# Sum pass of a graph-attention router: eight edge tiles a step, values in three bf16 parts

**Profiler page.** One profiled execution on the slowest core, in us unless ns is written; L12 is line 12 of the kernel. 1 busy time (PEld: TensorE's weight loads), 2 busy tenths in 40 slices (PEclk: granted clock), 3 DMA queues, 4 the chain that ended last, 5 costly groups with the idle time before them and its releaser, 6 DMA issues. The chain is left out here.

```text
span 10107.9 us, 171154 instructions
## 1 busy us (share of the span) xinstructions
PE 6327.0 (63%) x35336; PEld 4954.6 (49%) x35337; DVE 6084.1 (60%) x17911; ACT 1087.5 (11%) x4224; POOL 4711.4 (47%) x4704
## 2 busy tenths in 40 slices
PE   6979473655665655455665566454555436886997
PEld 3545252355555554245555455333333325776886
DVE  7778357466666665566666666645666556666232
ACT  0000131100000000100000000011111110000221
POOL 2323000477777777077777777506777651000000
PEclk7555697566666666566666666655555555555998
DMA  0000100344444445244444444502222683111000
GB/s 13 3 10 3 35 2 7 92 124 125 124 125 124 126 125 116 39 121 125 124 125 125 125 126 125 85 1 38 37 36 37 29 27 36 41 41 49 1 0 25
DMA packets 437052, 675.45 MB, mean 67 GB/s; under 512 B 95575, under 2 KB 328286, under 8 KB 436962
## 3 DMA queue, kind: packets, MB, share of 16 engines
q0 software_dynamic: 202560, 454.19, 23.0%
q1 hardware_dynamic: 233538, 219.73, 7.0%
q10 hardware_dynamic: 864, 0.39, 0.0%
HBM read 649.62 MB, written 24.36 MB: 67 GB/s over the span
## 5 line engine op out<-in xcount | busy, mean ns | idle before, releaser
L632 POOL DMA_INDIRECT att_kv_e<-kv,att_stage x3336 | 3338.6, 1001 | 2111.6 <-ACT att_stage L603 1102.7
L802 PE MATMUL att_ps_sum<-att_vals,att_hot 128*125 128x136 f32 x6672 | 1505.5, 392 | 1667.1 <-DVE att_vals L852 1667.0
L802 PEld LDWEIGHTS att_ps_sum<-att_vals,att_hot 128*125 128x125 f32 x6672 | 1273.7, 274 | 1872.3 <-issue 1849.6
L632 POOL DMA_INDIRECT max_rows<-rows,max_stage x1128 | 1066.1, 945 | 820.0 <-ACT max_stage L603 492.8
L790 PE MATMUL att_ps_q<-qs,att_hot_t 125*128 x10008 | 1251.7, 294 | 154.5 <-issue 124.8
L828 DVE TENSOR_TENSOR att_prod<-att_ps_q,att_kv_e 128x512 f32<-128x512 f32 x834 | 576.9, 692 | 1272.9 <-DMA att_kv_e<-kv,att_stage 1212.7
L790 PEld LDWEIGHTS att_ps_q<-qs,att_hot_t 125*128 125x128 bf16 x10008 | 1019.8, 135 | 332.3 <-issue 229.1
L1570 DVE CUSTOM_DVE_ANT_0 max_junk<-max_far,max_ps_b 125x256 bf16<-125x256 bf16 x2256 | 793.2, 417 | 449.5 <-PE max_ps_b L1533 449.1
L869 DVE TENSOR_TENSOR acc<-acc,att_ps_sum 125x136 f32 x1668 | 487.3, 292 | 359.7 <-DVE acc L869 354.4
L1533 PE MATMUL max_ps_b<-max_a_t,pick_head 12*125 12x256 bf16 x2256 | 553.8, 423 | 192.5 <-ACT max_a_t L1543 192.5
L813 ACT ACTIVATE att_vals<-att_clipped 128x32 f32<-128x32 f32 x834 | 191.4, 229 | 4108.1 <-DVE att_clipped L860 4108.1
(11 more groups left out here) (433 smaller groups left out, 8584.6 us busy)
## 6 DMA issues: line engine op xcount, KB each, us to landing
att_local<-gnn_loc_rows SPq DMA_DIRECT2D x834, 125.0 KB
att_kv_e<-kv,att_stage POOLq DMA_INDIRECT x3336, 3.0
max_local<-gat_loc_rows SPq DMA_DIRECT2D x282, 125.0 KB
gs_local<-gat_loc_rows SPq DMA_DIRECT2D x282, 125.0 KB
max_rows<-rows,max_stage POOLq DMA_INDIRECT x1128, 2.8
kv<-proj_kv_sb SPq DMA_DIRECT2D x100, 125.0 KB
X<-in_x SPq DMA_DIRECT2D x1, 6250.0 KB
out<-X SPq DMA_DIRECT2D x1, 6250.0 KB
```

Of the source, the lines that this page charges most:

```text
L632: pool.indirect_dma_start(rows(k, j, e), None, source, bass.IndirectOffsetOnAxis(ap=stage[:, j, e:e + 1], axis=0))\
L802: ins = pe.matmul(ps_sum[j % 2][0:NODE_TILE, p * 256:p * 256 + SUMS], hot[:, j, PAIR * p + e, :], vals[:, j % 2, PAIR * p + e, :], start=e ...
```

**Old kernel.**

| what | value |
| --- | --- |
| median of three runs | 10108.66 us (10105.27 to 10111.33) |
| profiled execution, its own time | 10109.98 us |
| its span | 10107.9 us |
| busy over the span: PE, DVE, ACT, POOL | 63%, 60%, 11%, 47% |
| sum pass, from its first to its last step | about 8424 to 9306 us |
| steps of the sum pass | 282, of 4 tiles each |
| 8700 to 8900 us: PE, DVE, ACT busy of 200 us | 161.08, 135.91, 14.01 us |

**Computes.**

```python
h = (x_flat @ W_gat).reshape(M, HEADS, NUM_EXPERTS)      # 4 heads x 4 experts
e = leaky_relu(a_src[src] + a_dst[dst], negative_slope=0.2)
e_max = segment_max(e, dst, num_segments=M)
ee = exp(e - e_max[dst])
denom = segment_sum(ee, dst, num_segments=M)
alpha = ee / (denom[dst] + 1e-16)
agg = segment_sum(h[src] * alpha[:, :, None], dst, num_segments=M)
```

**Modification.**

`neighbour_sum` takes WIDE = 8 tiles a step (141 steps). The one-hots are bf16. The three parts of the node values are fetched by one matmul a tile into 24 columns and added up by a `tensor_reduce` into `info` in SBUF. The weighted values are split into three bf16 parts (two copies on ScalarE, two subtractions on VectorE), and one bf16 matmul a tile sums all three parts (60 columns). The sums of a pair are added to `acc3`, 60 columns a node tile, whose three parts are added to `gacc` after the last step. The four multiplications of `weigh`, one a head, become one. The order of the parts and their lags change. `pipeline`, which `edge_steps` called with four slots, is called directly.

```diff
+WIDE = 8
+SPLIT_SUMS = SPLIT * (FE + FH)
...
-        hot = sb("hot", [LANES, SLOTS, GROUP, NODE_TILE])
-        hot_t = sb("hot_t", [NODE_TILE, 2, GROUP * LANES], BF16)
-        local = sb("local", [NODE_TILE, SLOTS, GROUP * LANES], BF16)
-        e_sb = sb("e_sb", [LANES, 2, GROUP, FH])
-        vals = sb("vals", [LANES, 2, GROUP, FE + FH])
+        node_no = sb("node_no", [LANES, WIDE, NODE_TILE], BF16)
+        hot = sb("hot", [LANES, 4, WIDE, NODE_TILE], BF16)
+        local = sb("local", [NODE_TILE, 4, WIDE * LANES], BF16)
+        hot_t = sb("hot_t", [NODE_TILE, 2, WIDE * LANES], BF16)
+        info = sb("info", [LANES, 2, WIDE, 2 * FH])
+        e_sb = sb("e_sb", [LANES, 2, WIDE, FH])
+        vals = sb("vals", [LANES, 2, WIDE, FE + FH])
+        rest = sb("rest", [LANES, 2, WIDE, FE + FH])
+        parts = sb("parts", [LANES, 2, WIDE, SPLIT, FE + FH], BF16)
+        acc3 = sb("acc3", [NODE_TILE, g.tiles, SPLIT_SUMS])
...
-                wait(pe, m["less"], k - 1)
-                for p in range(GROUP // PAIR):
-                    t = node_tile(pe, k * (GROUP // PAIR) + p)
+                wait(pe, m["info"], k - 1)
+                for p in range(pairs):
+                    t = node_tile(pe, k * pairs + p)
                     for e in range(PAIR * p, PAIR * (p + 1)):
-                        for n in range(SPLIT):
-                            ins = pe.matmul(ps_n[j % 2][:, e * 2 * FH:(e + 1) * 2 * FH],
-                                            hot_t[:, j % 2, e * LANES:(e + 1) * LANES], at(node_info, t)[:, n, :],
-                                            start=n == 0, stop=n == SPLIT - 1)
-                ins.then_inc(m["info"], 1)
+                        ins = pe.matmul(ps_n[j % 2][:, e * SPLIT * 2 * FH:(e + 1) * SPLIT * 2 * FH],
+                                        hot_t[:, j % 2, e * LANES:(e + 1) * LANES],
+                                        at(node_info, t).rearrange("p n f -> p (n f)"), start=True, stop=True)
+                ins.then_inc(m["fetched"], 1)
 
             def add_up(k, r, j):
-                pe.wait_ge(m["weighted"], k + 1)
+                pe.wait_ge(m["split"], k + 1)
                 pe.wait_ge(m["one_hots"], k + 1)
-                wait(pe, m["added"], 2 * (k - 2) + 2)
-                for p in range(GROUP // PAIR):
+                wait(pe, m["added"], pairs * (k - 2) + pairs)
+                for p in range(pairs):
                     for e in range(PAIR):
-                        ins = pe.matmul(ps_sum[j % 2][0:NODE_TILE, p * 256:p * 256 + FE + FH],
-                                        hot[:, j, PAIR * p + e, :], vals[:, j % 2, PAIR * p + e, :],
+                        ins = pe.matmul(ps_sum[j % 2][0:NODE_TILE, p * SPLIT_SUMS:(p + 1) * SPLIT_SUMS],
+                                        hot[:, j, PAIR * p + e, :],
+                                        parts[:, j % 2, PAIR * p + e].rearrange("p n f -> p (n f)"),
                                         start=e == 0, stop=e == PAIR - 1)
                 ins.then_inc(m["summed"], 1)
-            edge_steps(pe, total, [(-2, add_up), (1, fetch)])
+            steps(pe, [(-2, add_up), (1, fetch)])
...
         def _(act):
             def exps(k, r, j):
                 act.wait_ge(m["less"], k + 1)
+                wait(act, m["split"], k - 1)
+                act.activation(vals[:, j % 2, :, FE:FE + FH], e_sb[:, j % 2], ACT.Exp).then_inc(m["exps"], 1)
+
+            def high(k, r, j):
+                act.wait_ge(m["weighted"], k + 1)
                 wait(act, m["summed"], k - 1)
-                act.activation(vals[:, j % 2, :, FE:FE + FH], e_sb[:, j % 2], ACT.Exp).then_inc(m["exps"], 1)
-            edge_steps(act, total, [(0, exps)])
+                act.copy(parts[:, j % 2, :, 0, :], vals[:, j % 2]).then_inc(m["high"], 1)
+
+            def middle(k, r, j):
+                act.wait_ge(m["rest"], k + 1)
+                act.copy(parts[:, j % 2, :, 1, :], rest[:, j % 2]).then_inc(m["middle"], 1)
+            steps(act, [(-1, middle), (0, exps), (0, high)])
...
+            chain = Chain(dve, m["chain"])
+            dve.memset(acc3[:], 0.0)
+            chain(dve.tensor_copy(node_no[:], c.node_no[:, 0:1, :].broadcast_to([LANES, WIDE, NODE_TILE])))
             dve.wait_ge(m["tiles_in"], 16)
 
             def src_of(k):
-                return src_sb[:, bass.ds(k * GROUP, GROUP), :]
+                return src_sb[:, bass.ds(k * WIDE, WIDE), :]
+
+            def gather_info(k, r, j):
+                dve.wait_ge(m["fetched"], k + 1)
+                wait(dve, m["less"], k - 1)
+                dve.tensor_reduce(info[:, j % 2], ps_n[j % 2][:, 0:WIDE * SPLIT * 2 * FH]
+                                  .rearrange("p (e n f) -> p e f n", e=WIDE, n=SPLIT), AX, ALU.add).then_inc(m["info"], 1)
 
             def sums(k, r, j):
                 dve.wait_ge(m["info"], k + 1)
                 wait(dve, m["exps"], k - 1)
-                info = ps_n[j % 2][:, 0:GROUP * 2 * FH].rearrange("p (e f) -> p e f", e=GROUP)
-                dve.tensor_tensor(e_sb[:, j % 2], src_of(k)[:, :, FE:FE + FH], info[:, :, 0:FH], ALU.add)\
+                dve.tensor_tensor(e_sb[:, j % 2], src_of(k)[:, :, FE:FE + FH], info[:, j % 2, :, 0:FH], ALU.add)\
                     .then_inc(m["sums"], 1)
 
             def one_hot(k, r, j):
-                wait(dve, m["summed"], (k - SLOTS) + 1)
-                dve.tensor_tensor(hot[:, j], c.node_no[:],
-                                  own_tile(g, k), ALU.is_equal)\
-                    .then_inc(m["one_hots"], 1)
+                wait(dve, m["summed"], (k - 4) + 1)
+                dve.tensor_tensor(hot[:, j], node_no[:], g.loc[:, bass.ds(k * WIDE, WIDE)].unsqueeze(2)
+                                  .broadcast_to([LANES, WIDE, NODE_TILE]), ALU.is_equal).then_inc(m["one_hots"], 1)
 
             def near_hot(k, r, j):
                 dve.wait_ge(m["local_in"][j], (r + 1) * 16)
-                wait(dve, m["info"], k - 1)
+                wait(dve, m["fetched"], k - 1)
                 dve.tensor_scalar(hot_t[:, j % 2, :], local[:, j], c.lane_no[0:NODE_TILE, :], None, ALU.is_equal)\
                     .then_inc(m["near_hots"], 1)
 
@@ -1719,28 +1755,39 @@
 
             def less(k, r, j):
                 dve.wait_ge(m["leaky"], k + 1)
-                info = ps_n[j % 2][:, 0:GROUP * 2 * FH].rearrange("p (e f) -> p e f", e=GROUP)
-                dve.tensor_tensor(e_sb[:, j % 2], e_sb[:, j % 2], info[:, :, FH:2 * FH], ALU.subtract)\
+                dve.tensor_tensor(e_sb[:, j % 2], e_sb[:, j % 2], info[:, j % 2, :, FH:2 * FH], ALU.subtract)\
                     .then_inc(m["less"], 1)
 
             def weigh(k, r, j):
                 dve.wait_ge(m["exps"], k + 1)
-                for h in range(FH):
-                    ins = dve.tensor_tensor(
-                        vals[:, j % 2, :, h * EXPERTS:(h + 1) * EXPERTS],
-                        src_of(k)[:, :, h * EXPERTS:(h + 1) * EXPERTS],
-                        vals[:, j % 2, :, FE + h:FE + h + 1].broadcast_to([LANES, GROUP, EXPERTS]), ALU.mult)
-                ins.then_inc(m["weighted"], 1)
+                dve.tensor_tensor(vals[:, j % 2, :, 0:FE].rearrange("p e (h x) -> p e h x", h=FH),
+                                  src_of(k)[:, :, 0:FE].rearrange("p e (h x) -> p e h x", h=FH),
+                                  vals[:, j % 2, :, FE:FE + FH].unsqueeze(3)
+                                  .broadcast_to([LANES, WIDE, FH, EXPERTS]), ALU.mult).then_inc(m["weighted"], 1)
+
+            def rest_of(k, r, j):
+                dve.wait_ge(m["high"], k + 1)
+                dve.tensor_tensor(rest[:, j % 2], vals[:, j % 2], parts[:, j % 2, :, 0, :], ALU.subtract)\
+                    .then_inc(m["rest"], 1)
+
+            def low(k, r, j):
+                dve.wait_ge(m["middle"], k + 1)
+                dve.tensor_tensor(parts[:, j % 2, :, 2, :], rest[:, j % 2], parts[:, j % 2, :, 1, :], ALU.subtract)\
+                    .then_inc(m["split"], 1)
 
             def add_sums(k, r, j):
-                dve.wait_ge(m["summed"], k + 1)
-                for p in range(GROUP // PAIR):
-                    t = node_tile(dve, k * (GROUP // PAIR) + p)
-                    wait(dve, m["added"], 2 * k + p)
-                    dve.tensor_tensor(at(gacc, t), at(gacc, t), ps_sum[j % 2][0:NODE_TILE, p * 256:p * 256 + FE + FH],
-                                      ALU.add).then_inc(m["added"], 1)
-            edge_steps(dve, total, [(0, sums), (-1, weigh), (0, leaky), (2, near_hot), (1, one_hot), (0, less),
-                                    (-2, add_sums)])
+                for p in range(pairs):
+                    t = node_tile(dve, k * pairs + p)
+                    dve.wait_ge(m["summed"], k + 1)
+                    wait(dve, m["added"], pairs * k + p)
+                    dve.tensor_tensor(at(acc3, t), at(acc3, t), ps_sum[j % 2][0:NODE_TILE, p * SPLIT_SUMS:
```

(31 more changed lines are left out.)

**Estimate beforehand.** VectorE was taken to bound the sum pass, by instructions and address preparation: 6.24 + 0.14 = 6.38 us a step, times 141 is 900 us, 18 more; the ends add about 14. 10109 + 32 gives about 10140 us, range 10060 to 10205.

**After the run.** Run time went up by 0.61%.

The changed kernel takes 10168.8 us (median, 10158.32 to 10173.63), against 10107.71 us for the kernel before, timed again beside it: a ratio of 1.0061, 95% interval 1.005 to 1.0072. It is slower by 61 us. The profiled execution took 10175.3 us, its span is 10173.2 us.

A forecast was written before the change was run, and what follows sets the result against it.

The forecast's parts named there:

- What bounds the pass: Sum pass: VectorE sets the pace by instructions and address preparation; TensorE losing float32 passes and fetches frees no limiting engine.
- The instruction times: VectorE, each step: one-hot 1.12 us, reduce 0.28, two subtractions 0.46, near one-hot 0.41, sums and leaky 0.21, weighing 0.21.
- The strongest way to the other side: VectorE's all-bf16 one-hot at twice the rate: 0.52 us off each step, 73 us, about 10067 us; faster overall had chance 0.33.
- the row of adds: VectorE, each step: 0.87 us from the last subtraction's start for less step and first load, adds 3 x 0.85 + 0.21 = 2.76.
- an idle time of 0.14 us expected before the weighing: VectorE, each step: the single weighing takes 0.21 us, with 0.14 us of idle before it.
- The fill and drain: Ends of the sum pass: clearing the wide accumulator, three closing adds and longer fill and drain cost about 14 us more.
- The direction: Whole kernel: slower by over 0.2% had chance 0.44, against 0.33 for faster by over 0.2% and 0.23 within 0.2%.
- A way to a slower time that was named but not seen: Sum pass: ScalarE copies arriving late for VectorE's subtractions would make it slower than the sum; no size or own chance given.

**Why the prediction was right in its direction and half in its size.**

The prediction was a time of 10140 us, 32 us slower; it came to 61 us slower, within the range of 10060 to 10205 us.

**Main cause.** VectorE sets the pace of the sum pass, and its sequencer loads the tile number and forms the address ahead of each add, which leaves VectorE idle for some 0.7 us where nothing else executes meanwhile. The change leaves the number of these adds at 564 but puts four in a row, and the `less` step (it subtracts the node's maximum) right ahead of them waits for the `leaky` step (the leaky ReLU), which ends only then. The sequencer stands still at that wait, so that of the four addresses only a little of the first is prepared under cover; before, each first add of two was prepared while the one-hot ran. The idle time ahead of the adds rose from 215.5 to 394.8 us, 179 us more. It was paid for in part by 64 us less of VectorE's execution and 55 us less of other idle time: 61 us remain. With a fixed tile number in place of the loads and address arithmetic on VectorE, waits kept (the sums land in wrong node tiles), the idle time ahead of the adds is 16.6 us and the kernel takes 9819.6 us. With only VectorE's order altered, so that the long one-hot stands right ahead of the less step, it takes 10050.3 us.

A part of it isn't order. The changed code repeats the wait for the sums ahead of every add, and in the trace each add has one more semaphore instruction on the sequencer for it, and 0.07 us more. Over 564 adds that is an estimated 39 of the 61 us; no run took this wait out alone.

**What bounds the pass: right.** VectorE was said to set the pace, by instructions and by addresses, and TensorE's relief to bring nothing. TensorE's busy time in the pass fell by 429 us for no gain. (It was said to lose a third of its fetch matmuls; it lost two thirds, from 3384 to 1128, which changes nothing in the sum.) With three fetch matmuls a tile again, the kernel got 53 us faster, because the merged fetch gives VectorE a reduction of 352 ns a step. With float32 sums again it got 16 us faster. So at eight tiles a step and in this order of parts neither way of relieving TensorE was needed.

**The instruction times: right.** The one-hot was put at 1.12 us from start to start and took 1.10; the reduction 0.28 against 0.27; the near one-hot 0.41 against 0.40. The strongest way to the other side, a one-hot at twice the rate in bf16, didn't happen: 1000 bf16 elements took 1196 ns, 500 float32 ones 673 ns before, the same 1.05 ns an element. With the sums in float32 again, the one-hot of 1000 float32 elements took 1194 ns. The Trainium skill (Vector Engine (DVE) Microarchitecture Reference, section 5.1, on performance modes) says that one element read 16 times as an input of a two-source operation with 2-byte operands ran without the doubled rate. Here each edge's node number is read 125 times, and the trace agrees, by the 1196 and 1194 ns.

**The step that failed: the row of adds was sized too small.** The prediction took 0.85 us from add to add and 0.87 us from the start of the last subtraction to the first add, and said that the first add's load could hide behind other work. Measured were 0.92 us and 1.07 us. The 0.07 us from add to add are the semaphore instruction of the repeated wait, which the prediction put at nothing: from the check of the loaded number to the add it is 0.25 us instead of 0.18. The width of the adds isn't the reason, as it is 0.92 us too with adds of 20 columns. The 1.07 us hold the same 0.07; the rest is that the load does not start near the start of the last subtraction but 0.23 us later, when the leaky step has ended, and so the first add has 0.65 us of idle ahead of it. In return an idle time of 0.14 us expected before the weighing didn't appear, and the weighing starts 0.14 us after the last add instead of 0.21. The terms give 3 x 0.07 + 0.20 - 0.14 - 0.07 = 0.20 us a step; the mean step came to 6.55 us against the 6.38 forecast, which over 141 steps is 24 us of the missing 29. The fill and drain, put at 14 us, cost 11.5 us.

**How much of it was luck.** The direction was given a chance of 0.44 only, and the terms that were missed have both signs. The 39 us of the repeated wait were in no term; without them, by the same estimate, the kernel would be some 22 us slower, or 0.2%, against the 32 us forecast. So the direction did not hang on what was overlooked, but it was a near thing, and the other errors of a step (0.13, -0.14 and -0.07 us) partly cancel.

**The width and the rest.** The same rewritten pass with four tiles a step took 10348.4 us: doubling the width earned 180 us, and the other parts of the change together, at the old width, cost about 242 us over the kernel before. In that variant both adds of a step have 0.73 and 0.70 us of idle ahead of them, where the kernel before hid its first one, and over the pass it is 415.1 us. So it isn't the length of the row that makes the adds dear but what stands ahead of it: rows of four have 394.8 us behind the leaky and less steps, and 262.6 us with the one-hot right ahead of the less step.

**A way to a slower time that was named but not seen:** ScalarE's two copies late for the subtractions. Ahead of each of the two subtractions VectorE was idle for 0.5 us in the whole pass.

**What to carry to other kernels.**

Where an instruction's address comes from a number loaded at run time, count the sequencer's time for it (about 0.7 us of idle here) like an instruction, and place each such instruction behind a long one that doesn't need it, with no wait between them that is met late, and apart from the others. A wait that a row of them shares would be cheaper once, ahead of the row, by the estimate above. By order alone, the same work took 10168.8, 10050.3 or 9984.2 us here. Before relieving an engine, read how long it waits for the other one; work moved to the engine that sets the pace, such as a 0.35 us reduction that saves matmuls, is a loss. A releaser that is an engine's own last instruction can be a stand-in for its sequencer; a run that keeps the wait and drops the address tells.

**What the runs showed of the hardware.**

- VectorE's sequencer works ahead of its datapath: during a 1.19 us instruction it prepared one add and 0.33 us of the next. The Trainium skill (Vector Engine (DVE) Microarchitecture Reference, section 1.3) says that prepared instructions go into a hardware FIFO which the engine drains. The trace agrees: with the one-hot right ahead of the less step, the first load started 1.1 us before the less step executed.
- It stops at a wait that isn't met. In the changed kernel, and in those with three fetches, with float32 sums and with four tiles a step, the first load of a step started 0.15 us after the end of the leaky step, in the median of each. The Trainium skill (Vector Engine (DVE) Microarchitecture Reference, section 1.2) says that the semaphore wait of an instruction is issued before its opcode is read. The trace agrees, by these 0.15 us.
- A second semaphore wait ahead of an instruction with a run-time address was an instruction of its own on VectorE's sequencer and took 0.07 us of it (0.25 against 0.18 us from the check of the number to the add, 564 adds each).
- A load of one number from SBUF into a register took 300 ns on VectorE and 301 on TensorE. On TensorE these loads showed as 278 us of idle ahead of the fetch matmuls with bf16 sums, and hid with float32 sums, where it was 6.6 us.
- A short instruction between two dependent ones can be nearly free: taking out two subtractions of 0.32 us a step moved the pass by 14 us, with the shorter ends of the pass in it, since the sums step then waited 0.18 us for the reduction and the time from the leaky step to the first add stayed 1.17 us.
